# One gathered tile in 64 fetched row by row by SyncE, in a two-layer graph network

### Which function is being tuned?

```python
msg_in = jnp.concatenate([x[src], x[dst]], axis=1)
for t in range(4):
    h = jax.nn.relu(msg_in @ W1[t] + b1[t])
    m = h @ W2[t] + b2[t]
    score = jax.nn.sigmoid(msg_in @ attn_w[t] + attn_b[t])
    msgs = msgs + jnp.where((edge_type == t)[:, None], m * score[:, None], 0.0)
agg = jnp.zeros_like(x).at[dst].add(msgs)
# GRU update of x by agg, residual, layer norm; then x = layernorm(x + ...)
```

### What does the change do?

In 10 of the 26 rounds (every second one from the seventh on), GpSimd leaves out the last tile of the fourth step. SyncE fetches that tile. It first copies the row numbers of the ten tiles into a small DRAM tensor, so that each tile's 128 numbers lie in one row; for each tile it brings that row into partition 0 of SBUF. Over two units it then loads four row numbers into registers at a time and issues four DMAs, each of one row of `p_tab` (516 bytes), into one of two side buffers. These share the tile `zero`. When all 128 rows have landed and the ring slot is free, one DMA copies the side buffer into the ring. VectorE also waits for that copy (`far_ok`), and the waits on the slot's `landed` semaphore count one gather less in such rounds. GpSimd's loop now holds two rounds a pass. An increment of the semaphore `gate` follows more of the waits.

```diff
+FAR_TILES = (LOOPS - LEAD_LONG) // 2
+FAR_REGS = 4
+FAR_EARLY = 48
...
+            far_idx=nc.dram_tensor("far_idx_d", [FAR_TILES, P], u32).ap(),
...
+    def round_of(i, pace, tiles=TPS):
+        for h in range(slots):
+            e.wait_ge(idx_in[h], i * 16 + 16)
+            e.sem_inc(gate, 1)
+            e.wait_ge(used, i * slots + (h + 1))
+            e.sem_inc(gate, 1)
+            if pace:
+                e.wait_ge(paced, i * (slots * rate) + rate * (h + 1 - LEAD))
                 e.sem_inc(gate, 1)
...
+            gather_step(e, idx, table, buf, landed, h, range(tiles if h == slots - 1 else TPS))
+
+    with e.Fori(1, LEAD_LONG) as i:
+        round_of(i, False)
+    if far:
+        with e.Fori(0, FAR_TILES - 1) as q:
+            round_of(q * 2 + LEAD_LONG, True, TPS - 1)
+            round_of(q * 2 + (LEAD_LONG + 1), True)
+        round_of(LEAD_LONG + 2 * (FAR_TILES - 1), True, TPS - 1)
...
+        far = k["zero"][:, 0:2 * PW].rearrange("p (b f) -> p b f", b=2)
+        far_i = k["zero"][0:1, 2 * PW:2 * PW + P].bitcast(u32)
...
+        def last_landed(i, n=TPS):
+            if isinstance(i, int):
+                return i * (16 * TPS) + 16 * n - 16 * max(0, (i - (LEAD_LONG - 2)) // 2)
+            pair = (i - (LEAD_LONG - 2)) // 2
+            return pair * (16 * (2 * TPS - 1)) + (i % 2) * (16 * TPS) + 16 * TPS * (LEAD_LONG - 1)
...
+                first_far = (LEAD_LONG + 1) * SLOTS * TPS - 1
+                far_cols = dram["p_idx"][:, first_far:first_far + (FAR_TILES - 1) * 2 * SLOTS * TPS + 1:2 * SLOTS * TPS]
+                e.dma_start(dram["far_idx"].rearrange("q p -> p q"), far_cols, allow_slow_non_contiguous=True)\
+                    .then_inc(far_in, 16)
+                e.wait_ge(far_in, 16)
+                e.sem_inc(far_ok, 32)
+                far_regs = [e.alloc_register(f"far{n}") for n in range(FAR_REGS)]
+
+                def far_rows(b, lo, hi):
+                    for at in range(lo, hi, FAR_REGS):
+                        e.load(far_regs, far_i[:, at:at + FAR_REGS])
+                        for n, r in enumerate(far_regs):
+                            row = e.snap(r, min_val=0, max_val=NP * T - 1)
+                            e.dma_start(far[at + n:at + n + 1, b, :], dram["p_tab"][bass.ds(row, 1), :])\
+                                .then_inc(far_ld[b], 16)
+
+                def unit_io(g, rows=None):
                     e.wait_ge(xt_used, g + 1)
                     load_x_t(g, UN, usual)
+                    if rows is not None:
+                        b, lo = rows
+                        far_rows(b, lo, lo + FAR_EARLY)
                     store(g - 1, UN, usual)
                     e.wait_ge(xr_used, g + 1)
                     load_x_row(g, UN, usual)
+                    if rows is not None:
+                        far_rows(b, lo + FAR_EARLY, lo + P // 2)
+
+                with e.Fori(0, FAR_TILES // 2) as n:
+                    for b in range(2):
+                        at, g = n * 4 + (2 * b + LEAD_LONG), n * 4 + (2 * b + 1)
+                        e.dma_start(far_i, dram["far_idx"][bass.ds(n * 2 + b, 1), :]).then_inc(far_in, 16)
+                        e.wait_ge(far_ok, n * 32 + (16 * b + 16))
+                        e.sem_inc(gate, 1)
+                        e.wait_ge(far_in, n * 32 + (16 * b + 32))
+                        e.sem_inc(gate, 1)
+                        unit_io(g, (b, 0))
+                        unit_io(g + 1, (b, P // 2))
+                        e.wait_ge(far_ld[b], n * (16 * P) + 16 * P)
+                        e.sem_inc(gate, 1)
+                        e.wait_ge(used, at * SLOTS + SLOTS)
+                        e.sem_inc(gate, 1)
+                        e.dma_start(gp[:, SLOTS - 1, TPS - 1, :], far[:, b, :]).then_inc(far_ok, 16)
...
+                    if u == SLOTS - 1 and unit:
+                        e.wait_ge(landed[u], last_landed(i, FULL if gone else TPS))
+                        e.sem_inc(gate, 1)
+                        e.wait_ge(far_ok, far_count(i))
+                        e.sem_inc(gate, 1)
```

More of the change, by code:

```diff
@@ L650, in gather_step, with gather_loop @@
         ).then_inc(landed[h], 16)
-def gather_loop(e, idx, idx_in, table, buf, landed, used, gate, last_landed, paced, rate):
+def gather_loop(e, idx, idx_in, table, buf, landed, used, gate, last_landed, paced, rate, far=False):
     slots = len(landed)
[L658 to L661, removed]
-                e.sem_inc(gate, 1)
[L663 to L671, removed]
+    def round_of(i, pace, tiles=TPS):
[6 more added lines that the diff above has]
+                e.wait_ge(paced, i * (slots * rate) + rate * (h + 1 - LEAD))
+                e.sem_inc(gate, 1)
+            gather_step(e, idx, table, buf, landed, h, range(tiles if h == slots - 1 else TPS))
[6 more added lines that the diff above has]
+        round_of(LEAD_LONG + 2 * (FAR_TILES - 1), True, TPS - 1)
+    else:
+        with e.Fori(LEAD_LONG, LOOPS - 1) as i:
+            round_of(i, True)
     for h in range(slots):
@@ L1701, in edges1 @@
         landed = m.sems("landed1", SLOTS)
+        far = k["zero"][:, 0:2 * PW].rearrange("p (b f) -> p b f", b=2)
+        far_i = k["zero"][0:1, 2 * PW:2 * PW + P].bitcast(u32)
+        far_in, far_ok, far_ld = m.sem("far_in"), m.sem("far_ok"), m.sems("far_ld", 2)
         win_in, row_in = m.sems("win_in", 2), m.sems("row_in", 2)
@@ L1758, in own_f_count, with far_count @@
             return own_count(g, z) * OWN_F - (1 if z is first_rest else 0)
+        def last_landed(i, n=TPS):
[3 more added lines that the diff above has]
+            return pair * (16 * (2 * TPS - 1)) + (i % 2) * (16 * TPS) + 16 * TPS * (LEAD_LONG - 1)
+        def far_count(i):
+            if isinstance(i, int):
+                return 16 * max(0, (i - (LEAD_LONG - 2)) // 2) + 32
+            return (i - (LEAD_LONG - 2)) // 2 * 16 + 32
         with nc.Block(no_gpsimd_drain=True) as block:
@@ L1847, in _ @@
                 load_x_row(0, UN, usual)
-                with e.Fori(1, UNITS) as g:
+                first_far = (LEAD_LONG + 1) * SLOTS * TPS - 1
[13 more added lines that the diff above has]
+                def unit_io(g, rows=None):
                     e.wait_ge(xt_used, g + 1)
                     load_x_t(g, UN, usual)
+                    if rows is not None:
+                        b, lo = rows
+                        far_rows(b, lo, lo + FAR_EARLY)
                     store(g - 1, UN, usual)
@@ L1853, in _ @@
                     load_x_row(g, UN, usual)
+                    if rows is not None:
[15 more added lines that the diff above has]
+                        e.dma_start(gp[:, SLOTS - 1, TPS - 1, :], far[:, b, :]).then_inc(far_ok, 16)
+                with e.Fori(2 * FAR_TILES + 1, UNITS) as g:
+                    unit_io(g)
                 for (g, n), z, u in zip(REST, (first_rest, last_rest), (1, 0)):
@@ L1875, in _ @@
                     gather_step(e, idx, dram["p_tab"], gp, landed, u)
-                gather_loop(e, idx, idx_in, dram["p_tab"], gp, landed, used, gate, landed[SLOTS - 1], e_mm, NQ)
+                gather_loop(e, idx, idx_in, dram["p_tab"], gp, landed, used, gate, landed[SLOTS - 1], e_mm, NQ, far=True)
                 def root(g, n, c, z):
@@ L1946, in steps @@
                         if not last and not first:
-                            e.wait_ge(landed[u], i * (16 * TPS) + 16 * TPS)
+                            if u == SLOTS - 1 and unit:
+                                e.wait_ge(landed[u], last_landed(i))
+                            else:
+                                e.wait_ge(landed[u], i * (16 * TPS) + 16 * TPS)
+                            e.sem_inc(gate, 1)
                             load_idx(e, j + SLOTS, u)
@@ L2181, in clear_first, with edge_rows @@
                     e.memset(first_buf[:, some, :], 0.0).then_inc(zero_ok, 1)
-                def edge_rows(i, u, before, clear=False, final=False):
+                def edge_rows(i, u, unit, before, clear=False, final=False):
                     j, h = i * SLOTS + u, u % 2
@@ L2190, in edge_rows @@
                         e.wait_ge(iota_ok, 3)
-                    e.wait_ge(landed[u], i * (16 * TPS) + 16 * (FULL if gone else TPS))
+                    if u == SLOTS - 1 and unit:
+                        e.wait_ge(landed[u], last_landed(i, FULL if gone else TPS))
+                        e.sem_inc(gate, 1)
+                        e.wait_ge(far_ok, far_count(i))
+                        e.sem_inc(gate, 1)
+                    else:
+                        e.wait_ge(landed[u], i * (16 * TPS) + 16 * TPS)
                     for q, mine in enumerate(groups):
@@ L2340, in steps @@
                             adds(STEPS - 2, 0)
-                        edge_rows(i, u, not first or u > 0, first and u == 1, last)
+                        edge_rows(i, u, unit, not first or u > 0, first and u == 1, last)
                         if first and u == 0:
```

### What does the profiler show before the change?

How to read it: one execution, slowest core, us unless ns; L and a number is a source line. 1 busy time by engine, 2 the same in 40 slices (tenths; PEclk the granted TensorE clock), 3 DMA queues, 4 the chain that set the end, 5 groups by cost and what they waited for, 6 DMA issues and landing times. The chain is left out here.

```text
span 2809.1 us, 43652 instructions
## 1 busy us (share of the span) xinstructions
PE 1997.9 (71%) x9981; PEld 1557.0 (55%) x9981; DVE 1469.3 (52%) x3717; ACT 1323.8 (47%) x4373; POOL 1605.1 (57%) x1691
## 2 busy tenths in 40 slices
PE   6676788878888878878766765656656566666666
PEld 3454565556565656655545655656556555555655
DVE  6245444444444444444444445657656666665666
ACT  5454565656556556556523333334343334344343
POOL 6555455556565656656545545565656666656562
PEclk6778888989888989989877777777877777777788
DMA  8311122222222222222235553334434443434442
GB/s 252 82 38 38 50 54 55 68 58 66 62 58 62 64 55 68 61 54 70 65 112 148 147 133 80 93 87 100 93 91 93 93 97 91 99 90 95 94 99 49
DMA packets 220619, 236.10 MB, mean 84 GB/s; under 512 B 72860, under 2 KB 162888, under 8 KB 220139
## 3 DMA queue, kind: packets, MB, share of 16 engines
q0 software_dynamic: 53184, 109.45, 17.2%
q1 hardware_dynamic: 79419, 70.25, 8.2%
q10 hardware_dynamic: 87968, 55.87, 8.1%
HBM read 190.83 MB, written 44.57 MB: 84 GB/s over the span
## 5 line engine op out<-in xcount | busy, mean ns | idle before, releaser
L647 POOL DMA_INDIRECT gx<-node_d,idx x831 | 806.8, 971 | 593.4 <-issue 253.1
L647 POOL DMA_INDIRECT gp<-p_tab_d,idx x831 | 786.5, 947 | 571.8 <-issue 241.4
L1008 PEld LDWEIGHTS ps_a<-hot,msg 128*128 128x128 f32 x3324 | 452.9, 213 | 332.8 <-issue 300.9
L1008 PE MATMUL ps_a<-hot,msg 128*128 128x128 f32 x3324 | 491.8, 302 | 175.2 <-issue 111.1
L737 ACT ACTIVATE msg<-ws,y 128x32 f32<-128x32 f32 x2448 | 541.4, 312 | 18.3 <-DVE ws L713 12.6
L2013 PE MATMUL ps_e<-win,hot_x 128*128 128x129 f32 x1664 | 324.6, 366 | 248.0 <-issue 139.8
L2013 PEld LDWEIGHTS ps_e<-win,hot_x 128*128 128x128 f32 x1664 | 297.4, 272 | 264.8 <-issue 153.2
L713 DVE TENSOR_TENSOR ws<-ps_w,gx 128x256 f32<-128x256 f32 (+1 forms) x105 | 44.2, 421 | 521.5 <-remote 399.6
L190 ACT ACTIVATE h<-ps_h,b 128x512 f32<-128x512 f32 x208 | 141.4, 680 | 328.1 <-remote 158.7
L2102 PE MATMUL ps_g<-hot,hid 128*128 128x128 f32 x1664 | 241.8, 298 | 69.2 <-issue 68.4
L2150 DVE TENSOR_TENSOR hot_x<-key_row,ps_s 128x1024 f32<-128x1024 bf16 x104 | 126.3, 1215 | 308.3 <-remote 278.0
(11 more groups left out here) (293 smaller groups left out, 2418.6 us busy)
## 6 DMA issues: line engine op xcount, KB each, us to landing
win<-q_tab_d ACTq DMA_DIRECT2D x408, 64.5 KB
key_row<-key_row_d ACTq DMA_DIRECT2D x100, 256.0 KB
gx<-node_d,idx POOLq DMA_INDIRECT x831
gp<-p_tab_d,idx POOLq DMA_INDIRECT x831
p_tab_d<-acc SPq DMA_DIRECT2D x23, 516.0 KB
q_tab_d<-unit_area SPq DMA_DIRECT2D x36, 258.0 KB
q_tab_d<-acc SPq DMA_DIRECT2D x5, 774.0 KB, 3.9
emb<-emb_d SPq DMA_DIRECT2D x102, 32.0 KB
```

Source lines behind the costliest of these rows:

```text
L647: e.indirect_dma_start(out=buf[:, h, t, :], out_offset=None, in_=table, in_offset=bass.IndirectOffsetOnAxis(ap=idx[:, h, t:t + 1], axis=0) ...
L1008: last = e.matmul(ps_a[:, h, b, :], msgs[h].tile(t, b), hot[:, h, t, :], start=t == tiles.start, stop=t == tiles.stop - 1)
```

### What were the times without the change?

| what | value |
|---|---|
| median of 3 runs | 2803.7 us (2797.87 to 2817.15) |
| the profiled execution | 2811.28 us |
| its span | 2809.1 us |
| mean granted clock of TensorE | 0.806 of full speed |
| PE / PEld busy | 1997.9 us (71%) / 1557.0 us (55%) |
| DVE / ACT busy | 1469.3 us (52%) / 1323.8 us (47%) |
| POOL busy | 1605.1 us (57%) |
| gathers of the second loop (POOL, L647) | 831, 786.5 us busy, 571.8 us idle before them |

### What was expected?

The prediction took GpSimd's gather issue to set the average step of the second loop. Saving 12.5 to 15.5 us, less 3 to 6 us added, gave about 8 us less: 2796 us, range 2775 to 2850 us.

### What happened to the run time?

Slower: a run takes 12.1% more time than it did.

The kernel with the change took 3142.6 us (median of 10 runs), the kernel before 2806.6 us on the same chip. The ratio is 1.1215, with a 95% interval of 1.1171 to 1.126. The profiled execution took 3149.6 us, its span (from the first instruction to the last) is 3147.4 us, and the mean granted clock of TensorE was 0.779 of full speed.

What follows compares the result with a forecast made beforehand.

Steps and rivals of the forecast that it cites:

- What GpSimd's ten missing gathers save: Second loop, GpSimd: ten gathers fewer save 12.5 us if gaps between steps stay, 15.5 us if gaps grow with gathers.
- GpSimd's issue sets the average step: Second loop: GpSimd's gather issue, 1.25 us each and 10.0 us for eight, sets the average step of about 12.4 us.
- The charge for added waits and arithmetic: One setup transfer and a little register arithmetic for GpSimd, VectorE and ScalarE add an estimated 3 to 6 us.
- SyncE's rows fit into the rounds: SyncE's 128 row transfers (60 us) and 32 register loads (19 us) take 79 of 99 us in two rounds, fitting barely.
- The rival: SyncE sets the pace: at 3.6 us a batch, two rounds take 115 us, total 2960 us; slower by over 1%: 0.24.
- row transfers queuing with ScalarE's windows: One of two reasons offered for SyncE's batch of four taking over 3.1 us; the other was slower loads.

### Why was the prediction wrong?

**The main cause.** SyncE's instruction time became the pace of the loop. It fetched 64 rows in each round, in batches of one register load and four transfers with computed addresses. A batch took 4.05 us on average, 16 of them 64.8 us, and with SyncE's loads and stores for the node update the units came 67.9 us apart instead of 49.5 us. 20 such units make 368.5 us, of which 338.3 us were left in the span after small gains at both ends. With all 1280 transfers kept but from fixed rows, without register loads and address arithmetic, the kernel took 2827.6 us against 2833.9 us before, so it is the instruction time that carries the loss.

**What GpSimd's ten missing gathers save: in line with the runs.** The prediction said 12.5 to 15.5 us, less a charge for what was added. With the tile fetched as one block and everything else of the change in place, the kernel was 0.41% faster than before (ratio 0.9959, interval 0.9934 to 0.9985), 11.6 us net. That GpSimd's issue sets the average step before the change is in line with this.

**The charge for added waits and arithmetic: not seen.** It was put at 3 to 6 us, from no row, and no run shows it by itself. The same run kept the added waits and came within 1 us of the 12.5 us that the gathers alone should give, but its interval reaches from 4 to 19 us, too wide to settle a term of this size.

**That SyncE's rows fit into the rounds: the step that failed.** The prediction put 79 us of SyncE's work into two rounds of 99 us. Its first error is a size. A register load of four numbers took 1.12 us, not the 0.6 us it estimated; with a row at 0.43 us (it took 0.47 us from ScalarE's window transfers) an undisturbed batch is 2.86 us, and 32 of them 91.5 us. The Trainium skill, Runtime: NRT & Kernel Launch, "Instruction fetch mechanics", gives about 200 ns a register for loads of registers, which that page takes from HBM; an estimate from that is 0.8 us for four, and this trace, where they come from SBUF, shows 1.12 us. The prediction also left SyncE's other work out of the 79 us. With all of it, two units took 99.5 us in the run without gathers: undisturbed, the work was already as long as two rounds. Over 20 units that run averaged 50.4 us, so these sizes alone would have cost about 0.9 us a unit, an estimated 19 us in all.

**The second error is a missing term, and it is most of the loss.** The prediction took instruction times on SyncE as fixed. Beside GpSimd's gathers they aren't: a batch took 2.85 us (median) where no gather ran and 5.02 us (mean) wholly beside gathers. GpSimd gathers for about 39 us of each round (31.5 gathers of 1.25 us). As an estimate, 39 / 5.02 = 7.8 batches get done in that time, and the other 8.2 need 8.2 x 2.85 = 23 us, 62 us in all, to which SyncE's other transfers come; 67.9 us were measured. With GpSimd's gathers taken out of the loop and SyncE's code unchanged, batches fell back to a mean of 2.90 us and a unit to 50.4 us, and the kernel took 2719.6 us. So of the 18.4 us that a unit became longer, 17.5 us went with the gathers.

**The rival was named, and undersized.** The prediction's strongest way to the other side was this one, SyncE as the pace, at 3.6 us a batch and 2960 us. With SyncE's other work counted in, as 67.9 / 16, the batch was 4.24 us. The alternative it offered for the reason, row transfers queuing with ScalarE's windows, is not what happens: with the transfers kept and only the register work gone, nothing of the loss stayed. The evidence that should have moved the odds was in the trace of the kernel before. Four of ScalarE's window transfers, 1.86 us as a rule, once took 6.98 us, and all six pieces of register arithmetic in SyncE's own window transfers, five of them while GpSimd issued gathers, took about 0.7 us each (shortest, median and longest in ns):

```profile
2269.77 6.98 ACTq L1764 DMA_DIRECT2D win<-q_tab_d  x4
...
L1764 SPq FUSED_REGOPS  x6: 692/700/701, 1460.3 to 1486.2; - x6
```

In that whole trace 26% of SyncE's moves and register arithmetic beside gathers took over 0.5 us. The prediction used only the quick case.

**How a late SyncE stops the rest.** The rows themselves were hardly waited for: in the kernel after, SyncE's waits for their landing come to 4.4 us from 1700 to 3000 us. The unit's loads and stores stand in the same queue behind up to 48 rows. VectorE waited for the store 133.5 us and TensorE for the node load 89.6 us in 600 us, both within the streams that also run the edge steps, and GpSimd then waited for TensorE (207.7 us). With half the rows the kernel took 2837.2 us, ratio 1.0013 to the kernel before, but 16.5 us more than with the tile as one block; its units came 51.7 us apart. So work that about fills the round costs little, and what goes beyond it lengthens the loop.

**What stays open.** What it is in a gather that slows SyncE, GpSimd's issue or the transfers themselves, was not separated by a run. The trace of the kernel after hints at both: from 1700 to 2700 us SyncE's moves and register arithmetic took over 0.5 us in 1% of the cases with neither under way, in 15% (of 523) with the issue alone, and in 31% (of only 64) with the gathers' DMA packets alone. That it is the fetching of SyncE's long code is unlikely: with the row code in a loop, batches mostly beside gathers still took 1.85 times as long as those without, and the kernel before, which has no long row code, shows the same slow instructions. But in the run with the loop each transfer's issue was itself slower, so it is not a pure test.

### What carries over to other kernels?

A queue that looks idle has a capacity in instructions too, and here they, not the bytes, set the time: cost one pass of the added code with its register loads (1.12 us for four numbers) and its slow spells (beside gathers one in six moves and register operations took some 0.7 us here, instead of 0.03 or 0.04 us), add what the queue already does, and compare that sum, not the quick one, with the round. If it is over, everything else in that queue is late, and each consumer of it stops its own engine. Relieving GpSimd of a gather of 1.25 us was worth an estimated 1.2 us here (11.6 us for ten); doing the same tile by 128 single-row transfers kept SyncE at work through both units, 136 us, of which its other transfers are a few.

### What was not expected of the hardware?

- Beside GpSimd's indirect gathers SyncE's instructions, of all kinds, often take 0.7 us each, in runs of several; otherwise the same moves take 0.03 us and the arithmetic 0.04 us. With the gathers gone, none of the 1280 pieces of address arithmetic took over 0.056 us.
- The Trainium skill, DMA: Bandwidth & Descriptors, "Issuing engines are not separate DMA queues", says that issuing from several engines only saves the sequencer's time to initiate a DMA, "which is usually small relative to the DMA itself". For rows of 516 bytes this case shows that time deciding: 48 of them, with their register work, kept the issuing queue busy for 50.46 us, while the waits for their landing came to 4.4 us in 1300 us.
- The issue of a one-row transfer took 0.23 us with a fixed place in SBUF as its target and 0.72 us with a DRAM row from a register (medians without slow spells).
- 1280 transfers of 516 bytes, landing one row at a time beside gathers and windows, cost nothing that shows (ratio 0.9971, interval 0.9939 to 1.0003), as long as they were cheap to issue.
